# Image 1's load behind two transposes; the third mean behind a raw query; Wq and Wk rounded in parts; image 1's sums in other places

### What does this kernel compute?

```python
# layer 0; x is (16, 512, 32, 32), N = 1024 pixels, C = 512 channels, 8 heads of 64
x = x + conv(ln_c(x))                 # ln_c: each pixel over its 512 channels, eps 1e-6
t = to_tokens(x)                      # (16, 1024, 512)
t = t + ffn(ln_t(t))                  # ln_t: over the 512 channels, eps 1e-5
x = from_tokens(t)

def conv(x):
    q, k, v = split(w_qkv @ x)        # heads of 64 channels
    k = softmax(k, over pixels)
    q = softmax(q, over the 64 channels of a head)
    out = (q @ v.T) @ k               # per head
    return w_proj @ out + b_proj

def ffn(x):                           # Haar bands over pairs of tokens and channels
    ll, lh, hl, hh = haar(x)
    h = gelu(interp_to_512(ll) @ fc1_w.T + fc1_b)     # 2048 hidden
    return inverse_haar(h @ fc2_w.T + fc2_b, lh, hl, hh)
```

### What does the change do?

Image 1's load is issued behind the transposes of chunks 0 and 1, and Wv's load behind those of chunks 2 and 3. On GpSimd image 1's first channel sum moves between the two parts of Wq's low half, and the second between the low halves of Wk and Wv. On ScalarE Wq and Wk are rounded a part (256 rows) at a time at other places among the exponentials, and the second high part of the tokens comes before the third guess. On VectorE the third centring, the shift of chunk 3, Wk's scale, image 0's token centring and one gather stand elsewhere. On TensorE the raw query of chunk 2 comes before the third mean. The unread output of the weight bounds goes to another buffer.

```diff
--- before.py
+++ after.py
@@ -421,11 +421,13 @@
             for q in range(1, FIRST):
                 load_first(q)
             load_weights(K_PART)
-            sp.dma_start(xb[:, 1, :, :], x_dram[1]).then_inc(x1_in, 16)
             for t in range(2):
                 transposed(0, t)
+            sp.dma_start(xb[:, 1, :, :], x_dram[1]).then_inc(x1_in, 16)
+            for t in range(2, 4):
+                transposed(0, t)
             load_weights(V_PART)
-            for t in range(2, CHUNKS):
+            for t in range(4, CHUNKS):
                 transposed(0, t)
             for to, source in ((wp[:, :, :], wproj_dram), (bproj[:, :], bproj_dram), (fc1b[:, :], fc1b_dram),
                                (fc2b[:, :], fc2b_dram), (coef[:, :, :], coef_dram)):
@@ -521,9 +523,9 @@
                 add(xn_lo[:, rows(c), :, :], chunks(squares0[min(c, 2)][:, :, within(c)]), xn_hi[:, rows(c), :, :],
                     ALU.subtract).then_inc(xlo0, 1)
 
-            def weight_low(part):
+            def weight_low(part, ks=range(2)):
                 col = slice(COLUMN[part], COLUMN[part] + C)
-                for k in range(2):
+                for k in ks:
                     pool.wait_ge(w_hi_r[part], 2 * k + 2)
                     add(wq_lo[:, rows(k), col], scaled[part][:, rows(k), :], wq_hi[:, rows(k), col],
                         ALU.subtract).then_inc(w_lo_r[part], 1)
@@ -568,15 +570,17 @@
             first_square_sum(1)
             first_low(0)
             first_square_sum(2)
+            weight_low(Q_PART, (0,))
             first_low(1)
-            weight_low(Q_PART)
-            for c in range(2, 4):
-                first_low(c)
+            pool.wait_ge(x1_in, 16)
+            channel_pair(n1, xb[:, 1, :, :], 0)
+            channel_sum(n1, 0)
+            weight_low(Q_PART, (1,))
+            first_low(2)
+            first_low(3)
             weight_low(K_PART)
-            pool.wait_ge(x1_in, 16)
-            for h in range(2):
-                channel_pair(n1, xb[:, 1, :, :], h)
-                channel_sum(n1, h)
+            channel_pair(n1, xb[:, 1, :, :], 1)
+            channel_sum(n1, 1)
             weight_low(V_PART)
             for h in range(2):
                 square_pair(n1, sq_c1, h)
@@ -645,8 +649,8 @@
 
                 act.wait_ge(w_in[part], 16)
                 if part == V_PART:
-                    act.wait_ge(w_lo_r[Q_PART], 2)
-                nc.scalar.activation(unread, stage[part], ACT.Abs,
+                    act.wait_ge(w_row_max[K_PART], 1)
+                nc.scalar.activation(by_rows(e_flat), stage[part], ACT.Abs,
                                      accum_out=scale(part, 0)).then_inc(w_row_max[part], 1)
 
             def guess(norm, bank, h, eps, row, free=None):
@@ -661,12 +665,10 @@
                 act.wait_ge(norm.guessed, h + 1)
                 nc.scalar.activation(square, r, ACT.Square).then_inc(norm.guess_sq, 1)
 
-            def weight_high(part):
+            def weight_high(part, ks=range(2)):
                 act.wait_ge(w_scaled, 2 * part + 1)
-                if part == Q_PART:
-                    act.wait_ge(w_row_max[K_PART], 1)
                 col = slice(COLUMN[part], COLUMN[part] + C)
-                for k in range(2):
+                for k in ks:
                     to = scaled[part][:, rows(k), :]
                     copy(to, stage[part][:, rows(k), :], scale=scale(part, 4)).then_inc(w_hi_r[part], 1)
                     act.wait_ge(w_hi_r[part], 2 * k + 1)
@@ -706,6 +708,8 @@
                     wait(act, ek_lo_r, b - 1, 3)
                     if b:
                         act.wait_ge(t0.sq_added, 1)
+                    else:
+                        act.wait_ge(w_row_max[V_PART], 1)
                 elif j == 1:
                     wait(act, ek_last, b - 1, 1)
                 else:
@@ -814,26 +818,30 @@
             first_guess(1)
             first_square(2)
             q_high(0, 1)
+            weight_high(Q_PART, (0,))
             q_exps(0, 2)
+            first_high(1)
             first_guess(2)
-            first_high(1)
             q_high(0, 2)
+            q_exps(0, 3)
             weight_bound(K_PART)
-            weight_high(Q_PART)
-            q_exps(0, 3)
+            weight_high(Q_PART, (1,))
+            q_high(0, 3)
             first_high(2)
-            q_high(0, 3)
             q_exps(0, 4)
             first_high(3)
             q_high(0, 4)
+            weight_high(K_PART, (0,))
+            q_exps(0, 5)
+            weight_high(K_PART, (1,))
+            q_high(0, 5)
+            q_exps(0, 6)
             weight_bound(V_PART)
-            q_exps(0, 5)
-            q_high(0, 5)
-            weight_high(K_PART)
-            for t in range(6, CHUNKS):
-                q_exps(0, t)
-                q_high(0, t)
+            q_high(0, 6)
+            q_exps(0, 7)
+            q_high(0, 7)
             weight_high(V_PART)
+            act.wait_ge(w_lo_r[K_PART], 2)
             square(n1, xc, sq_c1, 0)
             k_tile(0, 0)
             k_high(0, 0)
@@ -1163,27 +1171,28 @@
             first_scale(0)
             q_normal(0, 0)
             q_shift_chunk(0, 1)
+            q_low(0, 0)
             first_centre(2)
-            q_low(0, 0)
             q_normal(0, 1)
             first_inverse(1)
             q_shift_chunk(0, 2)
             q_low(0, 1)
             first_scale(1)
             q_normal(0, 2)
+            q_shift_chunk(0, 3)
             first_inverse(2)
-            q_shift_chunk(0, 3)
             q_low(0, 2)
+            q_normal(0, 3)
             first_scale(2)
-            q_normal(0, 3)
             weight_diagonal(K_PART)
             q_shift_chunk(0, 4)
             q_low(0, 3)
             first_scale(3)
             q_normal(0, 4)
             for t in range(5, CHUNKS):
-                if t == 6:
+                if t == 5:
                     weight_scale(K_PART)
+                if t == 7:
                     weight_diagonal(V_PART)
                 q_shift_chunk(0, t)
                 q_low(0, t - 1)
@@ -1222,9 +1231,9 @@
                 if t:
                     q_low(1, t - 1)
                 q_normal(1, t)
-                if t in (3, 5):
-                    centre(t0, xb[:, 0, :, :], xb[:, 0, :, :], nbank[:, :], t // 2 - 1)
-                if t == 2:
+                if t in (2, 5):
+                    centre(t0, xb[:, 0, :, :], xb[:, 0, :, :], nbank[:, :], t // 4)
+                if t == 4:
                     gather(4)
             q_low(1, CHUNKS - 1)
             newton(t0, stat[0], 0, LN_T_EPS, guess_row)
@@ -1447,8 +1456,8 @@
             raw_query(0, range(2, J))
             first_mean(1)
             raw_query(1, range(J))
+            raw_query(2, range(J))
             first_mean(2)
-            raw_query(2, range(J))
             first_variance(1)
             raw_query(3, range(J))
             gram_chunk(0, 0)
```

### What did one profiled run look like?

The page is one execution under the profiler, slowest core; times in us unless marked ns, Lnnn a source line. Parts: engine busy times, 40 slices in busy tenths (PEclk is TensorE's granted clock), DMA queues, the critical chain, the costliest instruction groups (busy, mean ns, idle before and its releaser), DMA issues.

```text
span 328.1 us, 3625 instructions; the slowest of 8 cores (324.6 to 328.1 us)
## 1 busy us (share of the span) xinstructions
PE 301.3 (92%) x1328; PEld 191.0 (58%) x1328; DVE 224.7 (69%) x298; ACT 172.6 (53%) x241; POOL 161.3 (49%) x87
## 2 busy tenths in 40 slices
PE   7977869966999999999799999999989999999992
PEld 7633323422464588644344464688868878888871
DVE  0499269864188899689887672899698679732234
ACT  1445194758265853042554644572679969444430
POOL 1274155299959536262334713146727554994000
PEclk9999798996999999999999999999999999999998
DMA  6993422476002134934810000280000000014006
GB/s 145 286 320 88 130 48 50 96 192 196 0 0 61 69 82 112 202 118 88 140 32 0 2 0 3 96 278 9 2 0 0 2 0 1 0 73 186 0 0 257
DMA packets 27138, 27.58 MB, mean 84 GB/s; under 512 B 18416, under 2 KB 19568, under 8 KB 26736
## 3 DMA queue, kind: packets, MB, share of 16 engines
q1 hardware_dynamic: 27120, 27.35, 29.9%
HBM read 18.96 MB, written 4.19 MB: 71 GB/s over the span
## 4 chain that ended last, share of the span: by engine, by line
PE 63%; DVE 14%; ACT 9%; POOL 4%; DMA 4%; issue 2%; SPq 1%; DVEq 1%; ACTq 0%
PE ring L110 17%; PE ring L111 16%; PE ring L112 16%; DMA tokens<-in_x 4%; DVE q_sum L1035 2%; PE ring L1494 2%; PE qv_bank L110 2%; PE qv_bank L112 2%; PE qv_bank L111 2%; DVE q_max L1028 2%; DVE tokens L1003 1%; ACT ring L732 1%; POOL wq_lo L528 1%; DVE ring L1039 1%; PE ring L1371 1%
## 5 line engine op out<-in xcount | busy, mean ns | idle before, releaser
L1137 DVE TENSOR_TENSOR h_lo<-ring,h_hi 128x512 fp32r<-128x512 f32 x32 | 21.9, 686 | 27.9 <-PE qv_bank L112 18.3
L799 ACT ACTIVATE ring<-ring,fc1b 128x512 f32<-128x512 f32 x32 | 21.1, 658 | 30.0 <-PE ring L112 30.0
L110 PE MATMUL ring<-gq,xt_hi 128*128 128x512 f16 x64 | 25.7, 402 | 6.9 <-DVE early L997 3.2
L1060 DVE SCALAR_TENSOR_TENSOR w<-fc_staged,interp_taps,w 128x512 f32<-128x512 f32 x24 | 26.6, 1110 | 0.6
L110 PE MATMUL ring<-xn_hi,wq_hi 128*128 128x512 f16 x64 | 25.3, 396 | 0.6 <-DVE gq L1043 0.6
L111 PE MATMUL ring<-gq,xt_hi 128*128 128x512 f16 x64 | 25.7, 402 | 0.0
L112 PE MATMUL ring<-gq,xt_lo 128*128 128x512 f16 x64 | 25.3, 396 | 0.0
L110 PE MATMUL ring<-ek_hi,mt 128*128 128x512 f32 x64 | 25.3, 395 | 0.0
L111 PE MATMUL ring<-xn_lo,wq_hi 128*128 128x512 f16 x64 | 25.3, 395 | 0.0
L112 PE MATMUL ring<-xn_hi,wq_lo 128*128 128x512 f16 x64 | 25.2, 394 | 0.0
L112 PE MATMUL ring<-ek_hi,mt 128*128 128x512 f32 x64 | 24.9, 389 | 0.0
(11 more groups left out here) (238 smaller groups left out, 813.1 us busy)
## 6 DMA issues: line engine op xcount, KB each, us to landing
fc_staged<-in_fc_rows SPq DMA_DIRECT2D x8, 1024.0 KB, 6.6
out_dram<-tokens SPq DMA_DIRECT2D x8, 512.0 KB, 3.0
tokens<-in_x SPq DMA_DIRECT2D x1, 2048.0 KB, 19.9
w<-in_fc_t SPq DMA_DIRECT2D x1, 2048.0 KB, 9.0
tokens<-in_x SPq DMA_DIRECT2D x2, 512.0 KB, 8.4
staged<-in_wqkv_t SPq DMA_DIRECT2D x2, 512.0 KB, 9.6
tokens<-in_x SPq DMA_DIRECT2D x1, 1024.0 KB, 14.0
staged<-in_wqkv_t SPq DMA_DIRECT2D x1, 1024.0 KB, 15.7
```

What stands on the lines that cost most here:

```text
L110: nc.tensor.matmul(out, a_hi, b_hi, start=start, stop=False, skip_group_check=skip)
L799: nc.scalar.activation(hbank[i % RING], hbank[i % RING], ACT.Gelu, bias=fc1b[:, g:g + 1]).then_inc(h_act.sem, 1)
L1060: stt(to, fc1_st[:, u % 2, i, :], coef[:, m, i:i + 1], to, ALU.mult, ALU.add).then_inc(tap, 1)
L1137: tt(h_lo[:, i % RING, :], hbank[i % RING], h_hi[:, i % RING, :].bitcast(F32), ALU.subtract).then_inc(h_lo_r.sem, 1)
```

### How long did it take before?

| what | value |
|---|---|
| time, median of 3 runs | 330.45 us |
| the profiled execution's own time | 329.83 us |
| its span on the slowest core | 328.1 us (cores 324.6 to 328.1) |
| TensorE (PE) busy | 301.3 us, 92% |
| VectorE (DVE) busy | 224.7 us, 69% |
| ScalarE (ACT) busy | 172.6 us, 53% |
| GpSimd (POOL) busy | 161.3 us, 49% |
| TensorE busy from 20 to 40, 40 to 50, 70 to 80 us | 15.29 of 20, 6.95 of 10, 4.39 of 10 us |
| granted TensorE clock in those stretches | 0.91, 0.92, 0.78 |
| TensorE busy from 80 to 130 us | 50.0 of 50 us |

### What did the forecast say?

TensorE was taken to bound the kernel, 301 of 328 us busy. Terms 5.6 + 2.4 + 3.1 + 1.3 - 0.5 = 11.9 us at most, with 1.5 us taken back, gave 320 us, range 316.5 to 325.

### Did it help?

Change in run time: -3.0%.

The changed kernel took 321.09 us (median of 4 runs, 320.33 to 321.47) against 330.73 us for the kernel before, run beside it: a ratio of 0.9702, interval 0.9671 to 0.9733, 9.64 us less. The profiled execution took 320.33 us, its span 318.5 us on the slowest core (315.8 to 318.5 us).

A forecast was written before the change was run, and what follows sets the result against it.

The forecast's parts named there:

- the wait for image 1's sum: TensorE's 5.6 us wait for GpSimd's channel sums and 2.4 us of slow products behind it should go: 8 us.
- The second low part of the tokens: Made near 36.5 instead of 42.5, before ScalarE's third guess: TensorE's 3.1 us wait goes, and 1.3 us of half clock.
- The start: VectorE's second scaling ends near 34.3 instead of 33.6, so TensorE's products on transposed tokens start about 0.5 us later.
- The gain should carry to the end: Behind 91 us TensorE is nearly always busy, so the gain of the first 91 us should stay.
- the close succession of ScalarE, VectorE and TensorE: From 42 to 66 us they follow closely, Wk rounded between exponentials; 1.5 us of the gain taken back.
- The slower side: Image 1 landing beyond 55 holds up GpSimd's low parts of Wq and last tokens: about 332 us, chance 0.05.

### Why was the prediction right, and where it was not?

It said 320 us in a range of 316.5 to 325; measured were 321.09 against 330.73 us.

**The main cause is the wait for image 1's sum, as forecast.** Before, TensorE stood 5.6 us at image 1's mean and ran its next products at half clock, 0.43 instead of 0.22 us each for some 5 us. GpSimd came to that sum only behind Wk's low part, although it had stood idle for 8.18 us some 30 us earlier. Moving the first sum into that hole, alone, took the kernel before to 323.7 us (ratio 0.978), 7.3 of the 9.6 us. The forecast had 8.0 for it. In that run's trace 0.9 to 1.7 us of the wait remain, now for VectorE's scale of Wv, which the forecast did not count; that is enough for the 0.7 us that are lacking.

**What the forecast did not see: two edits cure the same wait.** Rounding Wk among the exponentials also brings GpSimd to the sums earlier (Wk's low part ends at 60.15 instead of 70.14 us). With the sums put back behind it, the wait is 0.7 us and the median span only 0.8 us longer; with Wk put back and the sums moved, the wait is 1.7 us, for Wv's scale, and the span 1.3 us longer; with both put back, the wait is 5.6 us again and the span 7.6 us longer. Each alone, on top of the other edits, is worth over 6 us; the second of them about one. So it is right that the sum's place removes the wait, and wrong to credit the whole wait to that move: in the changed kernel the gain does not hang on it.

**The second low part of the tokens, 3.1 + 1.3 us: right in mechanism, not isolated.** The forecast let ScalarE make its high part before its third guess (the start of the inverse deviation of image 0's last half), so that it comes near 36.5 us and the wait for the transposed tokens goes. It now begins at 33.65 instead of 42.47 us on the same core and nothing waits for the transposes behind it. With sums and Wk both put back, what remains of the change (this order, the split Wq, the loads, image 1's list) gained 2.9 us (ratio 0.9913), where the forecast had 4.4 less 0.5 for the start, 3.9. Up to image 1's second mean it gained 4.8 us on the median core; 0.8 us of that went again in image 1's query phase and about 1 us behind it. The second low part was not moved alone.

**The start: right.** The forecast had the first products on transposed tokens 0.5 us later. TensorE's wait for VectorE's second scaling grew from 3.2 to 5.0 us, because one more raw query is done before it and less behind it. These products begin 26.6 us after TensorE's first mean on the median core, 26.1 us before (26.1 to 27.7 us on the eight cores, 26.0 to 27.1 before). The loads alone do nothing (331.34 us, ratio 0.9995).

**"The gain should carry to the end": this step failed in part.** The forecast had summed up 11.9 us, took 1.5 us back for the close succession of ScalarE, VectorE and TensorE from 42 to 66 us, and put the loss behind 91 us at nothing. The succession cost little: from the first product on transposed tokens to image 1's second mean the kernel gained 10.0 + 2.6 = 12.6 us on the median core, where the sum without its 0.5 us for the start is 12.4. But image 1's query phase, 95.5 to 95.7 us before, now takes 96.1 us on four cores and 97.8 on the other four. With VectorE's list for image 1 put back as it was, it took 95.5 us again on both cores that could be read. In the changed kernel image 0's first centring stands one chunk earlier in that list: the 1.7 us wait for image 0's mean vanished, and a wait of about 2 us for VectorE's last low part came in its place (on two cores 0.8 and 1.1 us, with 1.9 and 1.5 us for transposed tokens before it), since VectorE has the same 75 us of work before it and waits 0.5 us longer for ScalarE. That the whole kernel loses by it was not shown: the spans with and without these moves are alike (316.55 and 316.6 us).

**So the closeness of 321.09 to 320 is in part luck.** The 1.5 us taken back for one place were not lost there, and a loss of about that size that was not forecast came in another. The 12.6 us gained, less 0.6 to 2.3 us in image 1's query phase and 0.7 us behind it, leave about the 10.4 us by which the median span fell.

**The slower side did not come.** The forecast feared that image 1's load, issued later, would hold GpSimd up, and had it land near 40 us; it landed at 38.5 us. That too is two misses that nearly cancel: the load was issued at 29.5 us and took 9.0 us, where the forecast had 31.5 and about 6 us, which makes 37.5 and not 40. GpSimd idled 2.75 us for it, and no product of TensorE waited on that.

### What carries over to other kernels?

When the longest wait of the bounding engine is for an engine that stood idle earlier, look in that engine's list for what stands ahead of the wanted piece without being needed first; one moved call gave here three quarters of the gain of a change of many edits. Before crediting an edit with a wait that went, ask which other edits reach the same wait: each of two can look worthless when only it is taken back. And a wait removed in a phase that another engine fills comes back in that phase; price it by the full list of that engine, not by the wait.

### What was not expected of the hardware?

**The same wait costs the clock on some cores only.** In image 1's query phase TensorE waits 2.04 us on core 1 and 2.06 us on core 3 of the changed kernel. The granted clock in the stretch that contains the wait and in the next one (5 us each; columns: stretch, length, busy us and instructions of PE, PEld, DVE, ACT and POOL, granted clock, DMA share, GB/s), core 1 and then core 3:

```profile
160.00:165.00 5.00, 2.96 (x10) 1.20 (x9) 4.54 (x9) 1.37 (x3) 1.98 (x2) 0.83 0.00 0
165.00:170.00 5.00, 5.00 (x21) 2.08 (x20) 2.09 (x3) 3.45 (x6) 3.92 (x3) 0.83 0.00 0
```

```profile
161.00:166.00 5.00, 2.94 (x14) 1.37 (x13) 3.55 (x7) 2.43 (x5) 3.61 (x2) 1.00 0.14 27
166.00:171.00 5.00, 5.00 (x24) 2.25 (x23) 2.20 (x4) 3.32 (x6) 2.19 (x2) 1.00 0.00 0
```

The four cores whose clock fell to 1.2 GHz behind the wait (waits of 2.04 to 2.06 us) took 97.8 us for the phase. Of the four that stayed at 2.4 GHz and took 96.1 us, two had the same wait (2.06 and 2.07 us) and two had it as 0.8 and 1.1 us. So the same wait was 1.7 us dearer on some cores; why on these and not on others was not shown.

**A small VectorE instruction lasted as long as GpSimd's.** The diagonal of a weight's row maxima (128x128) took 0.28 us where GpSimd was idle (Wv's in the kernel before). Beside GpSimd's work Wk's took 2.21 us in the kernel before and 1.78 us in the changed one, and Wv's 0.98 us in the changed one (core 1). In the changed kernel, Wk's and then Wv's:

```profile
45.57 2.13 POOL L530 TENSOR_TENSOR wq_lo<-early,wq_hi 128x1024 f16<-128x1024 f32 x1 [0.75 <-ACT wq_hi L640]
46.00 1.78 DVE L960 TENSOR_SCALAR row_max_diagonal<-identity,weight_scales 128x128 f32<-128x128 f32 x1
...
60.10 2.35 POOL L467 TENSOR_TENSOR pair_sum<-tokens 128x1024 f32<-128x1024 f32 x1
61.56 0.98 DVE L960 TENSOR_SCALAR row_max_diagonal<-identity,weight_scales 128x128 f32<-128x128 f32 x1 [0.35 <-ACT e_tmp L653]
```

Both times it ends 0.08 to 0.09 us after GpSimd's instruction (47.78 after 47.70, 62.54 after 62.45), whenever it began. The Trainium skill's page "SBUF — State Buffer" (section "SBUF: two separate sides") says that the port pair which GpSimd shares with some of VectorE's instructions is "an exclusive lock, not a bandwidth split", which goes to the one that starts first for its whole instruction. The trace agrees: GpSimd's instruction began first both times, and VectorE lost 1.5 and 0.7 us, both in the chain that ended last. Other VectorE instructions were not compared.
